# Three tasks of a shared FFN moved from ahead of the sparse phase to behind it

**Trace summary.** One profiled execution on the slowest core, in us unless ns is written; L12 is line 12 of the kernel. 1 busy time (PEld: TensorE's weight loads), 2 busy tenths in 40 slices (PEclk: granted clock), 3 DMA queues, 4 the chain that ended last, 5 costly groups with the idle time before them and its releaser, 6 DMA issues.

```text
span 938.2 us, 19122 instructions
## 1 busy us (share of the span) xinstructions
PE 885.1 (94%) x5846; PEld 788.9 (84%) x5847; DVE 694.8 (74%) x2380; ACT 551.1 (59%) x1590; POOL 434.3 (46%) x569
## 2 busy tenths in 40 slices
PE   8799999889999899999999999999999998879987
PEld 3478999778778799898999888999989987769976
DVE  7886776688896776776787677878687756767756
ACT  4454555356555666766567766667567755555542
POOL 0683787460400664333233343555358780336652
PEclk9899999999999999999999999999999999999989
DMA  9233545560100110000000005990001033034554
GB/s 348 94 130 91 160 141 170 121 138 1 57 1 1 28 31 1 1 1 1 1 1 2 1 1 172 319 322 14 2 24 40 30 120 139 31 89 131 151 184 174
DMA packets 52451, 81.32 MB, mean 87 GB/s; under 512 B 5824, under 2 KB 37184, under 8 KB 52352
## 3 DMA queue, kind: packets, MB, share of 16 engines
q1 hardware_dynamic: 44672, 58.26, 20.2%
q0 software_dynamic: 7680, 21.83, 7.6%
HBM read 40.01 MB, written 40.06 MB: 85 GB/s over the span
## 4 chain that ended last, share of the span: by engine, by line
PE 71%; DVE 14%; ACT 6%; issue 4%; DMA 2%; POOL 2%; SPq 0%; DVEq 0%; POOLq 0%; ACTq 0%
PE ps L782 36%; PE ps L787 28%; PE ps L1028 4%; DVE RR L1261 3%; ACT RR L1071 2%; PE ps L937 1%; PE ps L910 1%; DVE PA L1636 1%; DVE st L1302 1%; DMA FA<-xg 1%; DVE PA L1261 1%; DVE FA L1261 1%; PE ps L825 1%; DMA yr<-FA,IDX 1%; POOL yr L1765 1%
## 5 line engine op out<-in xcount | busy, mean ns | idle before, releaser
L1796 POOL TENSOR_SCALAR SP<-SP,RC 128x128 f32<-128x128 f32 (+1 forms) x256 | 192.4, 768 | 244.7 <-DVE RC L1685 244.4
L1261 DVE TENSOR_TENSOR RR<-ps,RR 128x256 fp32r<-128x256 f32 (+2 forms) x322 | 157.7, 525 | 69.4 <-ACT RR L1071 68.9
L787 PE MATMUL ps<-RR,RA 128*128 (+1 forms) x1002 | 178.1, 317 | 4.2 <-DVE RA L1261 3.8
L1071 ACT ACTIVATE RR<-ps 128x256 fp32r<-128x256 f32 (+2 forms) x322 | 137.1, 469 | 27.1 <-PE ps L782 24.7
L1230 ACT ACTIVATE SP<-SP,NB 128x128 f32<-128x128 f32 (+1 forms) x256 | 113.5, 444 | 67.2 <-DVE NB L1675 66.9
L787 PEld LDWEIGHTS ps<-RR,RA 128*128 128x128 f32 x1002 | 145.1, 191 | 8.6 <-issue 6.6
L782 PE MATMUL ps<-xh,RR 128*128 128x512 f32 x368 | 134.7, 410 | 0.0
L1636 DVE SCALAR_TENSOR_TENSOR PA<-R,IW,PA 128x128 f32<-128x128 f32 x240 | 92.7, 447 | 40.9 <-ACT R L1222 40.8
L1765 POOL DMA_INDIRECT yr<-FA,IDX x78 | 83.6, 1072 | 56.5 <-ACT FA L1071 24.7
L787 PE MATMUL ps<-RR 128*128 128x256 f32 x768 | 102.7, 283 | 2.3 <-DVE RR L1261 2.2
L787 PEld LDWEIGHTS ps<-RR 128*128 128x128 f32 x768 | 95.9, 189 | 3.4 <-DVE RR L1261 3.0
(11 more groups left out here) (236 smaller groups left out, 1918.9 us busy)
## 6 DMA issues: line engine op xcount, KB each, us to landing
xg<-stage SPq DMA_DIRECT2D x15, 1161.0 KB, 14.2
FA<-xg SPq DMA_DIRECT2D x78, 129.0 KB, 2.1
RAW<-wex_in SPq DMA_DIRECT2D x16, 352.0 KB, 7.0
RAW<-wex_in SPq DMA_DIRECT2D x16, 256.0 KB, 7.0
X<-yr POOLq DMA_DIRECT2D x6, 512.0 KB, 5.5
RAW<-yr SPq DMA_DIRECT2D x6, 512.0 KB, 6.1
RAW<-wsh_in SPq DMA_DIRECT2D x6, 384.0 KB, 7.3
X<-x_in SPq DMA_DIRECT2D x4, 512.0 KB, 4.9
```

Of the source, the lines that this page charges most:

```text
L787: return e.matmul(o, a, c, start=start, stop=stop, skip_group_check=True)
L1071: return e.activation(o, i, ACT.Copy)
L1261: return e.tensor_tensor(o, p, q, alu)
L1796: ins = e.tensor_scalar(SP[:, k, i, o:o + w], SP[:, k, i, o:o + w], RC[:, k, 2 * i + z:2 * i + z + 1], None, ALU.mult)
```

**Starting point.**

| what | value |
|---|---|
| time, median of 3 runs | 944.93 us (940.23 to 945.21) |
| profiled execution | 940.23 us, span 938.2 us |
| TensorE busy (PE) | 885.1 us, 94% |
| VectorE busy (DVE) | 694.8 us, 74% |
| ScalarE busy (ACT) | 551.1 us, 59% |
| GpSimd busy (POOL) | 434.3 us, 46% |
| mean granted clock of TensorE | 0.987 |

**Task.**

```python
def ffn(x):                          # x: (T, 256), T = 2048
    logits = x @ gate_w              # 8 experts
    scores = softmax(logits)
    topk_w, topk_idx = top_k(scores, 2)
    comb = zeros((T, 8)); comb[t, topk_idx] += topk_w
    g = silu(einsum('td,edh->teh', x, w_gate)) * einsum('td,edh->teh', x, w_up)   # H = 176
    routed = einsum('teh,ehd,te->td', g, w_down, comb)
    shared = silu(x @ sw_gate) * (x @ sw_up) @ sw_down                            # H = 352
    return routed + shared

x = x + 0.5 * ffn(layernorm(x))
x = x + attention(layernorm(x))      # 16 index heads, top 32 keys, 16 heads
x = x + 0.5 * ffn(layernorm(x))
```

**Modification.** The list of groups of the first call of `shared` becomes [0, 1] and that of the call behind the sparse phase [3, 2]. The first six fetches (`prefetch`) stand at slot 7 in place of slot 9, the new second slot of drain. The schedule of weight splits keeps its pace and loses its trailing entries. Behind the sparse phase four fills move to later slots. Nothing else changes.

```diff
@@ -122,15 +122,15 @@
             yield ("tables", 0)
         elif (s, late) == (2, 0):
             yield from [("zfill", 0), ("offs", 0, 7)]
-        o, p, q = (0, 0, 2, 4, 6, 8, 11, 14, 16, 16, 16, 16, 16)[s:s + 3]
+        o, p, q = (0, 0, 2, 4, 6, 8, 11, 14, 16, 16)[s:s + 3]
         if late:
             yield from low(*parts[p:min(q, 9)]) + split("act", "dve", *parts[max(p, 9):max(q, 9)])
         else:
             yield from lifts(*parts[o:p])
-        if (s, late) == (9, 1):
+        if (s, late) == (7, 1):
             yield from prefetch(0)
 
-    yield from shared(0, [0, 1, 3], fill1, 1)
+    yield from shared(0, [0, 1], fill1, 1)
 
     def fill2(j):
         names = [("sm", 1)] + [("wqi", k) for k in range(4)]
@@ -155,14 +155,14 @@
             yield from bring(("sm", 0))
         elif (s, late) == (1, 0):
             yield ("flip", "a", 0, 6, 7)
-        elif (s, late) == (2, 0):
+        elif (s, late) == (3, 0):
             yield ("gain", 0, 1, 1)
-        elif (s, late) == (2, 1):
+        elif (s, late) == (4, 1):
             yield from split("pool", "pool", ("sm", 0)) + weigh(("wqi", 4))
-        elif (s, late) == (3, 1):
+        elif (s, late) == (5, 1):
             yield from weigh(("wqi", 5)) + [("gain", 0, 3, 0)]
 
-    yield from shared(0, [2], fill3)
+    yield from shared(0, [3, 2], fill3)
     yield from [("gain", 0, 2, 0), ("gain", 0, 3, 1), ("gain", 0, 2, 1)]
     yield ("attention",)
     yield from [("project", 0, 0), ("iw", 0), ("qi", 0, 0)]
```

**After the run.** New time over old: 1.0097, so slower.

The changed kernel takes 951.5 us (median of 6 runs, 950.04 to 955.31) and the kernel before 943.01 us in its runs beside them: a ratio of 1.0097, 95% interval 1.0074 to 1.012. In a second set of runs, on the chip of experiments 1, 2, 4 and 5, it was 955.18 us against 941.48 us, a ratio of 1.0148 (1.0101 to 1.0194). The forecast was 955.5 us. Experiment 3 ran on another chip, where the kernel before took 940.83 us (7 runs).

A forecast was written before the change was run, and what follows sets the result against it. The moved tasks were taken to fill a TensorE wait ahead of the sparse phase but stand on TensorE's path behind it: +12.5 - 1.8 + 1 - 0.5 = +11.2 us on 944.93 us, given as about 955.5 us, range 950 to 960.

The forecast's parts named there:

- That the start of the sparse phase is set by the last scatter into xg, and the first block comes only 1.8 us earlier: Ahead of the sparse phase: TensorE runs dry near 70 us, stands until about 80.2 us; the phase begins 1.8 us earlier.
- 12.5 us more behind the sparse phase: Behind the sparse phase: the three moved tasks stand on TensorE's path and add 12.5 us.
- The wait of 3.05 us for the turned group: Behind the sparse phase: TensorE's 3.05 us wait stays, because its stage keeps its place in the second slot.
- 1 us for the clock at the start of the sparse phase: Start of the sparse phase: new idle time on TensorE lowers its granted clock, allowed for with 1 us.
- 0.5 us back: Weight splits and gains get one more slot of lead, estimated to save 0.5 us.
- The strongest way to no slowdown: Waits for gains and split weights at attention's start shrink by most added time, GpSimd ends scatters early: about 947 us.

The follow-up runs named there:

- experiment 1: The changed kernel run again with no edit, beside the kernel before: 955.18 us against 941.48 us.
- experiment 2: The changed kernel with group 3's three shared tasks left out of both places, order behind the sparse phase as before: 941.11 us, ratio 0.9992 to the kernel before.
- experiment 4: The changed kernel, nothing left out, with 39 dummy matmuls in TensorE's gap ahead of the sparse phase: 953.57 us, ratio 1.0122 to the kernel before.
- experiment 5: The changed kernel with group 3's three shared tasks left out and 39 dummy matmuls in the gap ahead of the sparse phase: 941.32 us, ratio 0.9992 to the kernel before.
- Experiment 3: The kernel without group 3's three shared tasks, plus 52 dummy matmuls behind the sparse phase: 951.75 us, ratio 1.0113 to the kernel before on its chip.

**Why the prediction was right, and which of its steps missed.**

**The main cause.** The three shared tasks of group 3 were free at the old place and are paid in full at the new one. Ahead of the sparse phase TensorE has to wait in any case: the last scatter into xg is issued by GpSimd at 74.5 us, the fetches wait for it, and the first block can be turned at 80.0 us. The tasks filled that wait up to 82.0 us. With them left out altogether the kernel took 941.11 us, a ratio of 0.9992 (0.997 to 1.0014) to the kernel before; with them behind the sparse phase it took 955.18 us in the same set of runs, 14.1 us more. With 52 dummy matmuls of 11.8 us in their new place, and no tasks, it took 951.75 us, 10.9 us over the kernel before on the same chip: there any work of TensorE counts.

**That the start of the sparse phase is set by the last scatter into xg, and the first block comes only 1.8 us earlier: right.** The first fetch left at 77.92 us (before 78.13 us), and the block was turned at 80.01 us instead of 82.04 us, 2.0 us earlier.

**12.5 us more behind the sparse phase, three tasks of 4.18 us each: right but for 0.8 us.** From the first shared matmul behind the sparse phase to KIH of group 0 it was 21.26 us before (164.67 to 185.93) and 33.00 us after (165.51 to 198.51): 11.7 us more. TensorE was busy for 13.98 of 14 us there. The wait of 3.05 us for the turned group stayed, at 3.06 us.

**1 us for the clock at the start of the sparse phase: this step missed, the term was nearly three times too small.** It was taken from a wait of 3.05 us behind which the clock was 0.82 over 4 us. Here the granted clock was 0.61 from 69 to 80 us, with TensorE busy for only 2.75 us of it, and 0.57 from 80 to 90 us, that is mostly at the lower level, 1.2 GHz; the six matmuls of a block took 2.12 us instead of 1.24 us. The sparse phase started 2.0 us earlier and ended 0.8 us later, so it took 2.9 us longer. With the gap filled by 39 dummy matmuls the clock stayed at 1.0, the phase was as long as before (82.7 against 82.6 us), and it ended 2.1 us earlier than in the change, so the 2.9 us are the clock's; but the time was 953.57 us, within the noise of 955.18 us, and with the tasks left out the dummies changed it from 941.11 to 941.32 us. With the tasks kept, the lead was lost by 265 us, most of it between 219 and 228 us, where VectorE sums index scores and the clock fell once more. The Trainium skill, "TensorE: Matmul & The Clock Gate", section "HAM oscillation — how this bites in real kernels", describes a kernel in which TensorE waits for a transfer, the gate takes the clock down, and the next matmuls start cold. The trace agrees in its last part, with 2.12 us for the matmuls behind a wait of 6.04 us for a fetch; but here the clock was down before that wait began, at 0.50 from 72 to 74 us, behind the wait of 2.28 us for a hidden tile.

**0.5 us back, because GpSimd's weight splits and the gains get one slot more of lead: not seen.** GpSimd even waited 4.75 us for the tasks' matmuls before its first split, as those weights are written over the moved tasks' input (RT):

```profile
179.67 0.40 POOL L1729 CAST RT<-stage 128x256 fp32r<-128x256 f32 x1 [4.75 <-PE ps L782]
```

The kernel before starts that split at 174.00 us, without such a wait. It cost nothing that shows: the lag to the kernel before was 12.58 us at group 0, 12.58 at group 1 and 12.63 at group 2.

**The sum.** Forecast were +11.2 us, which on 944.93 us is 956.1 us; the 955.5 us that were written do not follow from it. The profiled pair shows +12.6 us at the start of attention (11.7 - 2.0 + 2.9 - 0), a second profile of the changed kernel +11.8 to +12.8 us, and the medians +8.5 us (ratio 1.0097) in one set and +13.7 us (1.0148) in the other. The intervals of the two ratios overlap (1.0101 to 1.012), and the exact size is settled no better than these medians, 8.5 to 13.7 us. The total of 11.2 us came out nearer than its terms: the clock's was 1.9 us too small, the one for the tasks 0.8 us too large, and that these go opposite ways is luck. Runs of one kernel differ by several us, and the mean granted clock goes with it: 0.973 in the profiled run of 956.78 us, 0.98 in one of 950.04 us. In the two of them that were traced the falls late in the run lie at different places.

**The strongest way to no slowdown did not happen.** It asked that waits at the start of attention shrink by most of the added time, and that GpSimd end its scatters early. Leads of 1 to 2 us do vanish there, but the full 12.6 us passed through unchanged, and the last scatter was issued at 74.50 us, 0.2 us later than before.

**What to carry to other kernels.**

Work that stands ahead of a phase which must wait for something (here: all scatters before the first fetch) is free for as long as the wait lasts; before it is moved, read the time at which the awaited thing is ready and compare it with the time at which the filling work ends. Here it was 80.0 against 82.0 us, so that at most 2 us of a 12.5 us move could be won. To see where a difference arises, follow one marker that both kernels have through both traces: it separated a steady 12 to 13 us from 4 us late in one run that another run did not have. And a lead won early is worth timing to the end: 2 us of clock saved here by 165 us were gone by 265 us.

**What the runs showed of the hardware.**

GpSimd's splits hold up VectorE. The instruction of VectorE that sums index scores, with two inputs in SBUF, took 0.41 us in the mean when no split of GpSimd ran beside it (46 of 60 in group 0 of the kernel before). Of the other 14, ten took 0.69 to 1.58 us, 1.08 us in the mean, and each of these ten ended 0.14 to 0.28 us after a split, a cast or a tensor-tensor one, had ended (counted from their starts and ends in the trace). The splits themselves were not stretched: a tensor-tensor split of 128x512 took 1.28 us with no sum beside it (at 193.04 us) and 1.26 to 1.35 us with sums. Four sums in a row took 1.39 us at 208.63 us, just after GpSimd's splits ended, and 4.35 us among them. The kernel before:

```profile
204.02 4.35 DVE L1636 SCALAR_TENSOR_TENSOR PA<-R,IW,PA 128x128 f32<-128x128 f32 x4
204.71 1.29 POOL L1732 TENSOR_TENSOR RR<-stage,RR 128x512 fp32r<-128x512 f32 x1
206.03 0.72 POOL L1729 CAST RR<-stage 128x512 fp32r<-128x512 f32 x1
...
206.83 1.26 POOL L1732 TENSOR_TENSOR RR<-stage,RR 128x512 fp32r<-128x512 f32 x1
...
208.63 1.39 DVE L1636 SCALAR_TENSOR_TENSOR PA<-R,IW,PA 128x128 f32<-128x128 f32 x4
```

The Trainium skill, "SBUF — State Buffer", section "SBUF: two separate sides", says that a VectorE instruction with two SBUF inputs and a GpSimd instruction that reads SBUF take an exclusive lock on a shared pair of ports for their whole length, and the other one blocks. The rows agree: the longest sums, of 1.58 us, last until 0.28 us after a split of 1.28 us. So where VectorE's sums fall among the splits can take or give 1 us of a lead, as it did with the tasks left out and the gap filled (four sums of 2.47 us at 248.80 us, against 1.47 us in the kernel before); that this accounts for the whole loss is not shown. Whether such a lead would survive with the splits on another engine was not tried.

The clock can also fall while TensorE is busy: from 668 to 684 us of one execution it was busy for all 16 us at a granted clock of 0.79, and in another execution of the same kernel the clock there was 1.0. With the three tasks left out it fell near there as well, to 0.69 from 660 to 664 us, again with TensorE busy throughout. What brings such a fall stays open.
